# Writing out the loop over 32 groups and reordering the stages of five engines

## The diff under test

All five engines emit the 30 middle groups as straight code instead of a loop over pairs, so counts and addresses become constants. The lists in `ORDER` are permuted for each engine; no stage is added or dropped.

```diff
@@ -31,29 +31,29 @@
 
 ORDER = {
     "PE": [
-        ("kT", 0), ("z", 0), ("z", 1), ("xT", 0), ("sc", 0), ("vT", 0), ("gates", 0), ("unit", 0), ("logits", 0), ("unit", 1), ("route", 0),
-        ("out", "prev"), ("U", 0), ("kT", 1), ("unit", 2), ("PV", 0), ("inter", 0), ("vT", 1), ("unit", 3), ("unit", 4), ("decays", 0), ("sc", 1),
-        ("U", 1), ("unit", 5), ("PV", 1), ("out", 0), ("inter", 1),
+        ("z", 0), ("kT", 0), ("z", 1), ("xT", 0), ("sc", 0), ("vT", 0), ("gates", 0), ("unit", 0), ("logits", 0), ("unit", 1), ("route", 0),
+        ("out", "prev"), ("U", 0), ("kT", 1), ("PV", 0), ("unit", 2), ("decays", 0), ("inter", 0), ("vT", 1), ("unit", 3), ("sc", 1), ("unit", 4),
+        ("unit", 5), ("PV", 1), ("U", 1), ("out", 0), ("inter", 1),
     ],
     "ACT": [
         ("rms", "prev"), ("stats", 0), ("kT", 0), ("xn", 0), ("norms", 0), ("xT", 0), ("silu_z", 0), ("oHi", "prev"), ("silu_z", 1), ("gates", 0),
-        ("pre", 0), ("tap", 0), ("logits", 0), ("pre", 1), ("U", 0), ("kT", 1), ("softplus", 0), ("out", "prev"), ("norms", 1), ("pre", 2),
-        ("osq", 0), ("tap", 2), ("pre", 3), ("rms", 0), ("silu", 0), ("decays", 0), ("pre", 4), ("silu", 1), ("oHi", 0), ("squares", 0), ("silu", 2),
-        ("tap", 4), ("U", 1), ("pre", 5), ("silu", 3), ("out", 0), ("silu", 4), ("osq", 1), ("silu", 5),
+        ("pre", 0), ("tap", 0), ("logits", 0), ("pre", 1), ("U", 0), ("softplus", 0), ("kT", 1), ("out", "prev"), ("norms", 1), ("pre", 2),
+        ("osq", 0), ("tap", 2), ("rms", 0), ("silu", 0), ("silu", 1), ("pre", 3), ("decays", 0), ("pre", 4), ("squares", 0), ("oHi", 0), ("tap", 4),
+        ("U", 1), ("silu", 2), ("silu", 3), ("pre", 5), ("silu", 4), ("osq", 1), ("out", 0), ("silu", 5),
     ],
     "DVE": [
         ("rms", "prev"), ("stats", 0), ("xn", 0), ("og", "prev"), ("k_sum", 0), ("vscale", 0), ("xT", 0), ("vp", 0), ("D", 0), ("oLo", "prev"),
-        ("D", 1), ("kw", 0), ("logits", 0), ("P", 0), ("route", 0), ("softplus", 0), ("Sscan", 0), ("k_sum", 1), ("conv", 0), ("vscale", 1),
-        ("conv", 1), ("vp", 1), ("rms", 0), ("e_split", 0), ("factor", 0), ("conv", 2), ("og", 0), ("kw", 1), ("cumT", 0), ("P", 1), ("conv", 3),
-        ("oLo", 0), ("squares", 0), ("Sscan", 1), ("conv", 4), ("conv", 5),
+        ("D", 1), ("logits", 0), ("kw", 0), ("P", 0), ("route", 0), ("softplus", 0), ("Sscan", 0), ("e_split", 0), ("k_sum", 1), ("conv", 0),
+        ("vscale", 1), ("conv", 1), ("vp", 1), ("rms", 0), ("factor", 0), ("og", 0), ("kw", 1), ("P", 1), ("conv", 2), ("conv", 3), ("oLo", 0),
+        ("cumT", 0), ("squares", 0), ("Sscan", 1), ("conv", 4), ("conv", 5),
     ],
     "POOL": [
-        ("rms", "prev"), ("og", "prev"), ("qd", 0), ("halo", 0), ("cd", 0), ("halo", 1), ("halo", 2), ("halo", 3), ("tap", 0), ("halo", 4),
-        ("slots", 0), ("tap", 2), ("halo", 5), ("route", 0), ("factor", 0), ("cd", 1), ("og", 0), ("tap", 4),
+        ("rms", "prev"), ("og", "prev"), ("halo", 0), ("qd", 0), ("cd", 0), ("halo", 1), ("tap", 0), ("halo", 2), ("halo", 3), ("halo", 4),
+        ("slots", 0), ("cd", 1), ("route", 0), ("tap", 2), ("factor", 0), ("halo", 5), ("og", 0), ("tap", 4),
     ],
     "SP": [
-        ("eb", 1), ("qbd", 1), ("xn", 0), ("vbd", 0), ("vbd", 1), ("drop_out", 0), ("xs_out", 0), ("e_out", 0), ("qbd", "next"), ("s_out", "prev"),
-        ("spread", 0), ("cum_out", 0), ("cum_in", 0), ("s_out", 0),
+        ("eb", 1), ("qbd", 1), ("vbd", 0), ("s_out", "prev"), ("vbd", 1), ("e_out", 0), ("drop_out", 0), ("spread", 0), ("xn", 0), ("cum_out", 0),
+        ("qbd", "next"), ("cum_in", 0), ("s_out", 0), ("xs_out", 0),
     ],
 }
 NEXT = {"stats", "xn", "xT", "gates", "logits", "route", "factor", "softplus", "e_split", "decays", "cumT", "e_out", "spread", "xs_out", "unit", "pre", "conv", "silu",
@@ -120,15 +120,11 @@
         return 2 * self.n + {"prev": -1, "next": 2}.get(c, c)
 
 
-def steps_of(eng, engine, groups, body, ahead=0):
+def steps_of(engine, groups, body):
 
     body(Step(-1, -1, 1, FRONT, engine, groups))
     body(Step(0, 0, 0, FIRST, engine, groups))
-    pairs = (groups - 2 - ahead) // 2
-    with eng.Fori(0, pairs) as i:
-        body(Step(2 * i + 1, i, 1, WHOLE, engine, groups))
-        body(Step(2 * i + 2, i + 1, 0, WHOLE, engine, groups))
-    for n in range(2 * pairs + 1, groups - 1):
+    for n in range(1, groups - 1):
         body(Step(n, n // 2, n % 2, WHOLE, engine, groups))
     body(Step(groups - 1, (groups - 1) // 2, 1, LAST, engine, groups))
     body(Step(groups, groups // 2, 0, TAIL, engine, groups))
@@ -462,7 +458,7 @@
                     sp.sem_inc(sp_held, 1)
                     sp.dma_start(row(s_q, q), s_sb[:, :]).then_inc(s_stored, 16)
 
-        steps_of(sp, "SP", GROUPS, body, ahead=2)
+        steps_of("SP", GROUPS, body)
 
         sp.wait_ge(tok_cleared, 16)
         sp.wait_ge(xs_stored, 16 * GROUPS)
...
-        steps_of(pe, "PE", GROUPS, body)
+        steps_of("PE", GROUPS, body)
...
```

More of the change, by code:

```diff
@@ L716, in body @@
                     act.copy(s_sb[:, :], bank["vt"][:, :]).then_inc(emptied["vt"], 1)
-        steps_of(act, "ACT", GROUPS, body)
+        steps_of("ACT", GROUPS, body)
     @block.vector
@@ L926, in body @@
                                                      ALU.mult, ALU.add).then_inc(conv_step, 1)
-        steps_of(dve, "DVE", GROUPS, body)
+        steps_of("DVE", GROUPS, body)
     @block.gpsimd
@@ L1061, in body @@
                     pool.tensor_tensor(y, y, tap0[:, :, :], ALU.add).then_inc(first_tap_ready, 1)
-        steps_of(pool, "POOL", GROUPS, body)
+        steps_of("POOL", GROUPS, body)
         for i in range(2):
```

## The program it belongs to

```python
xn = _layernorm(x, axis=-1)
s = recurrence(xn, W_qkv, conv_w, W_z, W_b, W_a, dt_bias, A_log, W_out)
g = _silu(switch_ffn(xn, W_sw, b_sw, W1, b1, W2, b2))
return x + s * g

# recurrence
mixed = silu(causal_conv4(einsum('btd,cd->btc', x, W_qkv), conv_w))
q, k, v = split(mixed)                      # 16 heads of 32; q and k get an l2 norm
z = x @ W_z.T ; beta = sigmoid(x @ W_b.T)
g = -exp(A_log) * softplus(x @ W_a.T + dt_bias)
S = S * exp(g_t) + k_t (v_t * b_t)^T ; o_t = q_t S
out = (o * rsqrt(mean(o * o) + 1e-6) * silu(z)) @ W_out.T

# switch_ffn: top-1 routing, capacity NTOK / 8 for each expert
h = gelu(buf @ W1 + b1) ; expert_out = h @ W2 + b2 ; dropped tokens keep xs
```

## The kernel as it stood

| quantity | value |
|---|---|
| median of three runs | 3169.02 us |
| the profiled execution | 3168.69 us, its span 3166.9 us |
| busy over the span | TensorE 93%, VectorE 71%, ScalarE 57%, GpSimd 30% |
| phase A (up to about 1.65 ms), TensorE busy in 400 us of it | 362.16 us, at a mean granted clock of 0.96 |
| phase B, 1700 to 3166 us, TensorE busy | 1431.89 us of 1466, at 0.99 |
| DMA | 305.22 MB, mean 96 GB/s |

### One profiled run, no edit

One profiled execution on the slowest core, in us unless ns is written; L12 is line 12 of the kernel. 1 busy time (PEld: TensorE's weight loads), 2 busy tenths in 40 slices (PEclk: granted clock), 3 DMA queues, 4 the chain that ended last, 5 costly groups with the idle time before them and its releaser, 6 DMA issues. The chain is left out here.

```text
span 3166.9 us, 80257 instructions
## 1 busy us (share of the span) xinstructions
PE 2942.0 (93%) x29109; PEld 2555.2 (81%) x29109; DVE 2248.1 (71%) x4690; ACT 1793.0 (57%) x3256; POOL 948.6 (30%) x1239
## 2 busy tenths in 40 slices
PE   6999889998989889998996999999999999999997
PEld 5888888888878788887885888888888888888886
DVE  5888888988888888988893455555555556555555
ACT  4666666666666656666662455555555455555553
POOL 3333333333333333333332222221222222221212
PEclk9999999999999999999997999999999999999999
DMA  3222223222232222322225233433433223534421
GB/s 102 66 80 74 84 60 86 69 76 70 76 81 67 81 66 81 80 78 70 76 72 183 88 120 119 160 121 125 136 103 133 70 99 109 166 116 138 134 78 62
DMA packets 219714, 305.22 MB, mean 96 GB/s; under 512 B 53391, under 2 KB 103183, under 8 KB 219376
## 3 DMA queue, kind: packets, MB, share of 16 engines
q1 hardware_dynamic: 191728, 243.69, 24.8%
q0 software_dynamic: 27648, 56.81, 5.9%
HBM read 225.70 MB, written 68.26 MB: 93 GB/s over the span
## 5 line engine op out<-in xcount | busy, mean ns | idle before, releaser
L478 PE MATMUL bank_pj<-xT_hi,wT_hi 128*128 128x256 f32 x2048 | 617.7, 302 | 0.5 <-ACT kv L693 0.5
L479 PE MATMUL bank_pj<-xT_lo,wT_hi 128*128 128x256 f32 x2048 | 598.3, 292 | 0.9 <-issue 0.9
L480 PE MATMUL bank_pj<-xT_hi,wT_lo 128*128 128x256 f32 x2048 | 596.8, 291 | 0.0
L1395 DVE TENSOR_TENSOR hid_lo<-hid,hid_hi 128x512 fp32r<-128x512 f32 x256 | 177.3, 693 | 427.3 <-ACT hid_hi L1353 427.3
L478 PEld LDWEIGHTS bank_pj<-xT_hi,wT_hi 128*128 128x128 f32 x2048 | 413.7, 202 | 11.7 <-issue 6.3
L479 PEld LDWEIGHTS bank_pj<-xT_lo,wT_hi 128*128 128x128 f32 x2048 | 413.1, 202 | 1.1 <-issue 0.9
L480 PEld LDWEIGHTS bank_pj<-xT_hi,wT_lo 128*128 128x128 f32 x2048 | 411.8, 201 | 0.0
L1390 DVE TENSOR_TENSOR w_lo<-w_raw,w_hi 128x512 fp32r<-128x512 f32 x256 | 177.0, 692 | 168.9 <-ACT w_hi L1326 168.9
L925 DVE SCALAR_TENSOR_TENSOR kv<-pre,cw,kv 128x256 f32<-128x256 f32 x512 | 279.6, 587 | 6.8
L1326 ACT CAST w_hi<-w_raw 128x512 fp32r<-128x512 f32 x256 | 159.6, 623 | 216.7 <-PE bank_sc L1290 216.7
L1351 ACT ACTIVATE hid<-bank_o,b_e 128x512 f32<-128x512 f32 x128 | 88.3, 690 | 237.4 <-PE bank_o L1277 237.4
(11 more groups left out here) (246 smaller groups left out, 7834.6 us busy)
## 6 DMA issues: line engine op xcount, KB each, us to landing
w_raw<-in_W SPq DMA_DIRECT2D x64, 1024.0 KB, 7.1
xg<-in_x SPq DMA_DIRECT2D x32, 512.0 KB, 4.6
xs_tab<-xs SPq DMA_DIRECT2D x32, 512.0 KB, 4.5
qbd<-qc SPq DMA_DIRECT2D x256, 64.0 KB, 2.0
EB<-e_tab SPq DMA_DIRECT2D x256, 64.0 KB, 2.2
cumbc<-cum_tab SPq DMA_DIRECT2D x128, 128.0 KB, 3.0
vbd<-v_tm SPq DMA_DIRECT2D x256, 64.0 KB, 2.4
s_tab<-s_sb SPq DMA_DIRECT2D x64, 256.0 KB, 2.6
```

What stands on the lines that cost most here:

```text
L478: pe.matmul(dst, ah, bh, start=i == 0, stop=False)
L479: pe.matmul(dst, ah, bl, start=False, stop=False)
L480: mm = pe.matmul(dst, al, bh, start=False, stop=i == len(pairs) - 1)
L1395: dve.tensor_tensor(hid_lo[f % 2][:, :], hid[f % 2][:, :], hid_hi[f % 2][:, :].bitcast(F32), ALU.subtract).then_inc(hid_lo_ready, 1)
```

## Forecast, written ahead of the run

Phase A was taken as bound by TensorE, busy 362.16 of 400 us. From 3169 us, less 98 for loop jumps, plus 10 for VectorE's slack, less 5 for the order, came 3076 us, range 3030 to 3120 us.

## Measured

Run time went down by 2.8%.

The changed kernel takes 3080.8 us (median of four runs, 3074.72 to 3082.3) against 3169.23 us (the three runs of before and one more), a ratio of 0.9717 with a 95% interval of 0.9701 to 0.9734: 88 us less. 3076 us had been predicted. The profiled execution took 3074.72 us, its span is 3073.0 us; it was the fastest of the four, so what its trace saves against that of before, 94 us, is some 6 us more than the medians do.

What follows compares the result with a forecast made beforehand.

Steps and rivals of the forecast that it cites:

- The jump of each pass costs 4.6 us of idle time and 1.9 us by the low clock behind it, 98 us in 15 passes: TensorE at phase A's loop edge: straight code removes the idle gap and the slow matmuls after it, 98 us saved.
- TensorE's gap is the jump back: Phase A, between passes: TensorE's 5.05 us idle, released by nothing shown and absent between groups inside a pass, is the loop's jump.
- VectorE has less slack in the shorter groups: 10 us given back: Phase A: groups of about 47 us stay above VectorE's 42.7 us but leave it less slack, so 10 us are added.
- The new order gains 5 us: Phase A stages: part of the output product's 27.9 us wait for VectorE could be won; counted as 5 us.
- inter(1): Phase A: with U(1) after PV(1), inter(1) has only the output product to hide the state's copy and scan behind.
- The stall of 6.5 us in each group: Strongest counter-case: U(1) close to inter(1) stalls TensorE, 208 us over 32 groups, about 3280 us; slower by over 0.2%: 0.06.
- Eight groups in 400 us, 50 us a group: Phase A before the change: a 400 us window was read as holding eight groups, 50 us elapsed for each.
- 47 us predicted: Phase A after the change: a group was to take about 47 us, still above VectorE's 42.7 us.
- Only phase A changes: Unstated in the prediction: its sum has terms for phase A alone and none for phase B, the experts.

Runs made afterwards that it cites:

- run 166: Not a run label: "run" is a verb here; in the changed kernel, 166 TensorE instructions lie between the loop's last branch and the next block's fetch.

## Review

### Why the prediction was right in its sum, and which steps missed

The main cause of the 88 us is that the loop edges of phase A, the phase over the token groups, are gone. With the loop written out and the old order kept, phase A got 96.2 us shorter, from 1652.0 to 1555.8 us; with the new order in the kept loop it got 34.6 us shorter; with both 123.0 us. Phase B, the experts, gave 29.1 us of it back. (These lengths are from one traced execution each. The traces save 94 us in all, the medians 88.)

- *The jump of each pass costs 4.6 us of idle time and 1.9 us by the low clock behind it, 98 us in 15 passes.* The mechanism is right and the sum came out: with only the loop written out TensorE was idle for 66.9 us less and busy for 30.0 us less over the same products, 96.9 us together, and the mean granted clock went from 0.95 to 0.99. That it came out so close is in part luck. 15 passes jump back 14 times, and 14 x 6.5 us is 91 us; and the idle time saved is not the 64.6 us alone: another 25.3 us, once in each pass some 34 us behind the jump, nearly went as well, while 15 us more were spent waiting ahead of and within the products with the state (inter). The Trainium skill, in "Runtime: NRT & Kernel Launch", section "Instruction fetch mechanics", says that a taken branch to code outside the fetched window of two pages has to wait until it is fetched. The traces agree on the wait: phase A's loop has 2907 instructions on TensorE, 186 KB, and cost 63.0 to 64.6 us of such gaps in every kernel that kept it there. They do not agree on the window: 1717 instructions in 7 blocks of 16 KB, the loop of phase B before the change, were jumped back over five times without a fetch, so on TensorE it is larger, and the measurement decides.
- *TensorE's gap is the jump back.* True: with the loop kept on TensorE alone its 63.0 us of gaps stayed whole. But it is not all of it. All engines jump at about the same time, and the gaps hide one another. With the new order and the loop written out on TensorE alone, phase A fell by 39.6 us, because VectorE then stood still for 37.2 us at its own edges and TensorE waited 47.2 us for the normalized input; written out on the other four alone it fell by 3.7 us; on all five by 88.4 us.
- *VectorE has less slack in the shorter groups: 10 us given back.* Not seen. With the old order phase A gained 96.2 us, against 98 us without this term, the wait of the output product for VectorE stayed at 28.4 us, and in the changed kernel VectorE is busy for 368.5 us of 400 while TensorE is busy for 389.2.
- *The new order gains 5 us.* Mis-sized: 34.6 us in the loop, by traces and by medians; in straight code 26.8 us by the traces (1555.8 to 1529.0) and 18 us by the medians (3098.8 to 3080.8 us). The wait of the output product for VectorE shrank from 27.9 to 5.4 us, and 20.5 us of short waits ahead of U, the product for the state update, went away. The prediction was wary of inter(1), the product with the new state, since U(1) comes so late before it. It does wait, but the waits at both inter stages are 0.7 us each and 24.6 us in all, 11.5 us of them right behind the output product, at the start of inter(1). The stall of 6.5 us in each group, and with it the time of 3280 us, did not come.
- *Eight groups in 400 us, 50 us a group.* A pass of two groups takes 102.6 us in the trace of before (the gaps at 1044.9 and 1147.5 us), so a group takes 51.3 us; this changes no term of the sum. In the changed kernel a group takes some 46 us, against 47 us predicted.
- *Only phase A changes.* This step failed, though no sentence said it: the sum took phase B as fixed. It took 29.1 us more, because the loop over the experts, kept whole in TensorE's instruction memory before, was fetched anew in each of its passes: 42 fetches of 16 KB in 900 us instead of 6, and at each of five edges a gap of 3.0 to 3.5 us and a stretch at the level of 1.2 GHz (granted clock 0.50). With that loop written out on TensorE too, phase B took 1432.0 us and the kernel 3054.1 us.

So a sum of -93 us met a measured -88 us because two misses cancel, and that is luck: phase A gained 123 us, 30 us more than was counted (10 us not given back, some 22 us more from the order, 2 us less from the loop), and phase B took 29 us.

Why phase B's loop fell out of memory is shown as far as this: it is the place of the loop, not the code ahead of it. It has 1717 instructions, 110 KB. Two kernels settle it, which add 98 or 150 semaphore increments in front of TensorE's changed program, 1.8 ms ahead of the loop. The same section of the Trainium skill gives blocks of 16 KiB and 128 KiB for TensorE; in these runs a fetch is 16.4 KB, and the loop stayed when it touched 7 blocks by the measured block ends. In the changed kernel it touches 8: from its last branch to the fetch of the next block run 166 instructions, 51 before the change, and a loop of 1717 fits in 7 blocks of 256 with at most 75 left over. With 98 increments it touches 7 again, and phase B took 1432.1 us with 6 fetches. With 150 it ends some 8 to 21 instructions past a block's end (an estimate from the times of the fetches around the branch), and phase B took 1464.5 us with 42 fetches. Where it touches 8 blocks, each pass fetches nine, so one of them lies beyond the loop; that this block ahead is what no longer fits beside 8 is argued, not shown. What stays open is why the block ends lie some 27 instructions off from a plain count of instructions once the program is long; a count alone had the kernel with 150 touch 7.

### What to carry to other kernels

Where several engines each run a loop that doesn't fit in their instruction memory, look for an idle stretch of 3 to 5 us released by nothing at the edge, and add the low clock behind it; write the loop out on all engines: with TensorE left in its loop 84.7 of the 88.4 us stayed, with the four others left in theirs 48.8 us. Code that grows in front moves every loop behind it: compare the untouched phases too, by their own start and end and by the count of instruction fetches, and write out a hot loop near the size of the memory rather than trust its place. A releaser named at a loop edge may only have ended at the same time; writing out that one loop on that one engine tells.

### What the runs showed of the hardware

- A loop edge costs TensorE 4.6 us of idle time and about 2 us by the clock when the body (2907 instructions) is fetched anew, 3.0 to 3.9 us and 2.5 to 3.0 us with 1717 instructions fetched anew (the four kernels with these gaps), and no time at all when those stay in memory (0 us of waits in phase B, at a clock of 1.00).
- 52 instructions more or less at the start of a program, 1.8 ms ahead of the loop, make a difference of 32.4 us (1464.5 against 1432.1 us of phase B, on two chips).
- A semaphore increment on TensorE takes 0.15 us from one to the next: 150 of them held the first transpose back to 24.0 us, 98 to 16.0 us.
- Straight code does not starve TensorE: it was busy for 389 us of 400 while its program came in at one block of 256 instructions every 8.4 us (167 fetches in the 1400 us from 100 us on).
